# A state-space layer and a mixture of experts in one kernel: the first batch's rows spread by selector matmuls, gates read from PSUM, step sizes formed by GpSimd

## What was changed

For the first batch, TensorE spreads delta to the 16 states: a matmul of a 0/1 selector (`sel`, a new input) with 32 rows of delta fills the PSUM bank, ScalarE takes the exponential in place. The first four groups do so in f32, the others in two f32r terms (`xhi`, `xlo`). The first quad of dx is spread in the same way and multiplied by a copy of B in SBUF; the other seven quads of dx still go by HBM. Delta of the first batch is neither stored nor loaded, and the loads of the shared expert's weights and of x start later. Delta and dx of the later batches are formed by GpSimd. ScalarE makes no copy of g: g stays in its PSUM bank, where VectorE reads it for all eight gates (steps `v0` to `v7`), and GpSimd has no gates. Stores of delta and dx are cut into 32 partitions each, and the tables are set anew.

```diff
 BANK = {"down0": 0, "dp": 1, "z0": 2, "z1": 1, "down1": 0, "turn0": 2, "turn1": 1, "back0": 1, "back1": 2,
-        "logits": 0, "C": 1, "g0": 2, "u0": 0, "tokens": 1, "g1": 2, "u1": 0, "g2": 1, "u2": 2, "ranks": 0,
-        "g3": 1, "u3": 2, "g4": 0, "u4": 1, "g5": 2, "u5": 0, "g6": 1, "u6": 2, "g7": 0, "u7": 1}
+        "logits": 0, "C": 1, "x0": 0, "x1": 2, "x2": 0, "x3": 2, "tokens": 1, "ranks": 0}
+BANK |= {f"g{i}": 2 - i % 2 for i in range(NI)} | {f"u{i}": 0 for i in range(NI)}
...
-TENSOR_AT = {0: ["down0.2", "dp"], 1: ["down0.3", "z0"], 2: ["z1"], 3: ["down1.0"],
-             4: ["turn0", "turn1", "down1.1"], 5: ["down1.2"], 6: ["down1.3"], 11: ["back0", "back1"],
-             14: ["logits", "C", "g0"], 15: ["u0"], 16: ["tokens", "g1"], 17: ["u1"], 18: ["g2"], 19: ["u2"],
-             20: ["ranks", "g3"], 21: ["u3"], 22: ["g4"], 23: ["u4"], 24: ["g5"], 25: ["u5"], 26: ["g6"],
-             27: ["u6"], 28: ["g7"], 29: ["u7", "B"], 30: ["down0.0"], 31: ["down0.1"]}
-VECTOR_AT = {3: ["down0"], 4: ["turn0", "turn1"], 6: ["delta"], 7: ["down1"], 8: ["dx"], 12: ["back0", "back1"],
-             16: ["u0"], 17: ["tokens", "first"], 18: ["u1", "second"], 20: ["u2", "ex"], 21: ["ranks", "rows"],
-             22: ["u3"], 24: ["u4"], 26: ["u5"], 28: ["u6"], 30: ["u7"]}
-POOL_AT = {5: ["rstd"], 17: ["g0"], 19: ["tok"], 21: ["g2"], 22: ["scatter0"],
-           23: ["scatter1"], 24: ["scatter2"], 25: ["g4"], 26: ["scatter3"], 27: ["scatter4"], 28: ["scatter5"],
-           29: ["g6", "scatter6"], 30: ["scatter7"]}
-TENSOR_0 = {10: ["dp"], 11: ["z0", "z1"], 20: ["C"], 29: ["B"]}
-SCALAR_0 = {10: ["dp"], 11: ["z0", "z1"], 15: ["log"], 21: ["C"]}
-VECTOR_0 = {15: ["delta"], 17: ["dx"]}
-POOL_0 = {}
+TENSOR_AT = {0: ["down0.2", "dp"], 1: ["down0.3", "z0"], 2: ["z1"], 3: ["turn0", "turn1"], 4: ["down1.0"],
+             5: ["down1.1"], 6: ["down1.2"], 7: ["down1.3"], 8: ["back0", "back1"], 10: ["logits"], 11: ["C", "g0"],
+             12: ["tokens", "u0"], 13: ["g1"], 14: ["u1"], 15: ["g2"], 16: ["u2"], 17: ["ranks", "g3"], 18: ["u3"],
+             19: ["g4"], 20: ["u4"], 21: ["g5"], 22: ["u5"], 23: ["g6"], 24: ["u6"], 25: ["g7"], 26: ["u7"],
+             29: ["B", "down0.0"], 30: ["down0.1"]}
+VECTOR_AT = {3: ["down0"], 4: ["turn0", "turn1"], 9: ["down1"], 10: ["back0", "back1"], 13: ["tokens", "first"],
+             14: ["u0", "second"], 15: ["v0"], 16: ["u1"], 17: ["v1"], 18: ["u2", "ranks"], 19: ["ex", "v2"],
+             20: ["rows", "u3"], 21: ["v3"], 22: ["u4"], 23: ["v4"], 24: ["u5"], 25: ["v5"], 26: ["u6"], 27: ["v6"],
+             28: ["u7"], 29: ["v7"]}
+POOL_AT = {5: ["rstd"], 7: ["delta"], 9: ["dx"], 17: ["tok"], 21: ["scatter0"], 22: ["scatter1"], 23: ["scatter2"],
+           24: ["scatter3"], 25: ["scatter4"], 26: ["scatter5"], 27: ["scatter6"], 28: ["scatter7"]}
+TENSOR_0 = {7: ["dp"], 11: ["z0", "z1"], 20: ["C"], 29: ["B"]}
+SCALAR_0 = {9: ["dp"], 12: ["z0"], 13: ["z1"], 14: ["log"], 22: ["C"]}
+POOL_0 = {16: ["delta"], 18: ["dx"]}
...
+            def spread(dst, n, parts):
+                dt, k, q = n // 16, n // 4 % 4, n % 4
+                r = slice(32 * q, 32 * q + 32)
+                for t, (which, rows) in enumerate(parts):
+                    mm = nc.tensor.matmul(dst[:, :], which[r, k, :], rows[r, dt, :], start=(t == 0),
+                                          stop=(t == len(parts) - 1))
+                return mm
+            def expand(n):
+                if n == 0:
+                    pe.wait_ge(first["delta"], 1)
+                elif n == 4 or n == 16:
+                    pe.wait_ge(first_lo, n // 16 + 1)
+                if n >= 3:
+                    pe.wait_ge(scanned, n - 2)
+                parts = [(sel, rel_0)] if n < 4 else [(sel_r, xhi), (sel_r, xlo)]
+                spread(da[n % 3], n, parts).then_inc(expanded, 1)
...
+            expand(0)
+            pe.wait_ge(first["dx"], 1)
+            for q in range(4):
+                w = fill(0, f"x{q}")
+                filled_by(spread(w, q, [(sel, lnt)]), 0, f"x{q}")
+                if q < 2:
+                    expand(q + 1)
             for b in range(NB):
                 if b == 1:
                     pe.wait_ge(const_ready, SETUP_ACT)
                     pe.wait_ge(dconst, SETUP_DVE)
                     pe.wait_ge(down_in, 16)
                 for n in range(NG):
+                    if b == 0 and n > 2:
+                        expand(n)
...
-                    if i == 0:
-                        se.wait_ge(sums_out, 16 * (m + 1))
                     if i >= 2:
-                        se.wait_ge(gated_ready[i % 2], NI // 2 * m + i // 2)
-                    act_(gh[:, i % 2, :], w[:, :], ACT.Copy, scale=0.5)
-                    drained_by(act_(th[:, i % 2, :], w[:, :], ACT.Tanh, scale=0.5), m, name)
+                        drain_of(se, m, f"u{i - 2}")
+                    elif m > 0:
+                        drain_of(se, m - 1, f"u{i + NI - 2}")
+                    act_(th[:, i % 2, :], w[:, :], ACT.Tanh, scale=0.5).then_inc(th_ready, 1)
...
+            act_(bb[:, :], b_p[:, :], ACT.Copy).then_inc(bb_ready, 1)
+            act_(ex[:, :], col("alog")[:, 0:TT], ACT.Exp)
             se.wait_ge(dconst, SCAN_DVE)
             for b in range(NB):
                 for n in range(NG):
                     k, q = (NG * b + n) // 4, n % 4
-                    wide_is_in(se, 0, k, q)
-                    if NG * b + n >= 3:
+                    decay = da[(NG * b + n) % 3][:, :]
+                    if b == 0:
+                        se.wait_ge(expanded, n + 1)
+                        delta = decay
+                    else:
+                        wide_is_in(se, 0, k)
                         se.wait_ge(scanned, NG * b + n - 2)
-                    act_(da[(NG * b + n) % 3][:, :], wide[0][k % RING][:, q, :], ACT.Exp,
-                         scale=aneg[:, n:n + 1]).then_inc(decay_ready, 1)
+                        delta = wide[0][k % RING][:, q, :]
+                    act_(decay, delta, ACT.Exp, scale=aneg[:, n:n + 1]).then_inc(decay_ready, 1)
+                    if b + n == 0:
+                        prep(0, "C")
+                        act_(sel_r[:, :, :], sel[:, :, :], ACT.Copy).then_inc(first_hi, 1)
+                    if b == 0 and n < DT:
+                        se.wait_ge((first["delta"], delta_ready)[n], 1)
+                        act_(xhi[:, n, :], rel_0[:, n, :], ACT.Copy).then_inc(first_hi, 1)
...
-                if name == "delta":
-                    ve_.wait_ge(z_log, m + 1)
-                    tt(out=rel[:, :, :], in0=rel[:, :, :], in1=lnt[:, :, :], op=ALU.add).then_inc(delta_ready, 1)
-                else:
-                    ve_.wait_ge(delta_ready, m + 1)
-                    ve_.wait_ge(x_in, 16 * (m + 1))
-                    tt(out=lnt[:, :, :], in0=rel[:, :, :], in1=xT[:, :, m * L:(m + 1) * L],
-                       op=ALU.mult).then_inc(dx_ready, 1)
             def drive(k):
                 b = k // NQ
                 ve_.wait_ge(b_ready, b + 1)
-                for q in range(4) if k == 0 else (None,):
-                    wide_is_in(ve_, 1, k, q)
-                    at_ = wide[1][k % RING][:, :, :] if q is None else wide[1][0][:, q:q + 1, :]
-                    wide_b = b_p[:, :].unsqueeze(1).to_broadcast([P, 4 if q is None else 1, L])
-                    tt(out=at_, in0=at_, in1=wide_b, op=ALU.mult).then_inc(bx_ready, 4 if q is None else 1)
-                    if q is not None:
-                        scan(0, q)
+                wide_is_in(ve_, 1, k)
+                at_ = wide[1][k % RING]
+                wide_b = b_p[:, :].unsqueeze(1).to_broadcast([P, 4, L])
+                tt(out=at_[:, :, :], in0=at_[:, :, :], in1=wide_b, op=ALU.mult).then_inc(bx_ready, 8 if k == 1 else 4)
+            def drive_first(q):
+                ve_.wait_ge(bb_ready, 1)
+                w = filled(ve_, 0, f"x{q}")
+                drained_by(tt(out=wide[1][0][:, q, :], in0=w[:, :], in1=bb[:, :], op=ALU.mult), 0, f"x{q}")
             def scan(b, n):
                 ve_.wait_ge(decay_ready, NG * b + n + 1)
-                ve_.wait_ge(bx_ready, NG * b + n + 1)
+                if NG * b + n < 4:
+                    drain_of(ve_, 0, f"x{n}")
...
-                    if i % 2 and m < LAST:
-                        gate(m, i)
+                elif name[0] == "v":
+                    i = int(name[1:])
+                    drain_of(ve_, m, f"u{i}")
+                    w = filled(ve_, m, f"g{i}")
+                    drained_by(nc.vector.scalar_tensor_tensor(out=act[:, i, :], in0=w[:, :], scalar=0.5,
+                                                              in1=act[:, i, :], op0=ALU.mult, op1=ALU.mult),
+                               m, f"g{i}")
...
-                elif name[0] == "g":
-                    i = int(name[1:])
-                    drain_of(po, m, f"u{i}")
+                elif name == "delta":
+                    po.wait_ge(z_log, m + 1)
```

(131 more changed lines are left out.)

51 lines of the change are left out of this document (29 added, 22 removed).

## What the kernel has to compute

```python
# x: (4, 512, 256); L = 512 steps, 256 channels, 16 states
def attn(x):
    xp = x @ W_x.T                                   # delta_p (64), B (16), C (16)
    delta = softplus(delta_p @ W_dt.T + b_dt)        # (b, l, 256)
    A_bar = exp(delta[..., None] * A)                # (b, l, 256, 16)
    Bx = delta * B * x
    h[t] = A_bar[t] * h[t - 1] + Bx[t];  y[t] = sum_n h[t] * C[t]
    return y + x * D
def ffn(x):                                          # T = 2048 tokens
    top2 of x @ router_w, softmax over the two
    combined = sum over the two of score * ((silu(g) * u) @ w2[e]),  g, u = split(x @ w1[e])
    shared = (silu(x @ w_gate) * (x @ w_up)) @ w_down
    return combined + shared
x = layernorm(x + attn(x));  x = layernorm(x + ffn(x))
```

## Where the time went without the edit

| | |
|---|---|
| time, median of 3 runs | 699.65 us (699.29 to 700.82) |
| the profiled execution | 699.05 us, its span 697.2 us |
| busy: PE, DVE, ACT, POOL | 475.8, 437.5, 252.9, 296.5 us |
| first and last start of a scan (L820, x128) | 36.6 and 402.6 us |
| 160 to 260 us: DVE busy, DMA share, moved | 91.79 us, 0.95, 226 GB/s |
| 440 to 697 us: PE busy, granted clock | 224.88 us, 0.95 |
| moved by DMA | 112.31 MB |
| chain that ended last | PE 27% of the span, DMA 3% |

### Its profile

One profiled execution on the slowest core, in us unless ns is written; L12 is line 12 of the kernel. 1 busy time (PEld: TensorE's weight loads), 2 busy tenths in 40 slices (PEclk: granted clock), 3 DMA queues, 4 the chain that ended last, 5 costly groups with the idle time before them and its releaser, 6 DMA issues. The chain is left out here.

```text
span 697.2 us, 7916 instructions
## 1 busy us (share of the span) xinstructions
PE 475.8 (68%) x2062; PEld 329.4 (47%) x2062; DVE 437.5 (63%) x577; ACT 252.9 (36%) x424; POOL 296.5 (43%) x254
## 2 busy tenths in 40 slices
PE   5014022524868849478576888999999999999930
PEld 1001000111434534245343566787888888888820
DVE  0147099689799897999999963883333333333304
ACT  3313154354433554332543334542322223222203
POOL 0025057457358665478655840601332322323223
PEclk9999555665898977997886989999999999999985
DMA  2494998799999799789997266462333333333236
GB/s 62 130 291 159 286 234 255 190 225 232 249 224 240 177 242 239 200 193 233 241 275 182 69 262 235 123 196 38 54 49 52 54 54 52 49 53 47 32 54 209
DMA packets 41354, 112.31 MB, mean 161 GB/s; under 512 B 9424, under 2 KB 25808, under 8 KB 32080
## 3 DMA queue, kind: packets, MB, share of 16 engines
q1 hardware_dynamic: 34160, 102.46, 56.4%
q0 software_dynamic: 7152, 9.34, 8.5%
HBM read 94.06 MB, written 19.05 MB: 162 GB/s over the span
## 5 line engine op out<-in xcount | busy, mean ns | idle before, releaser
L1153 POOL TENSOR_TENSOR hc<-h,cc 128x512 f32<-128x512 f32 x128 | 167.7, 1323 | 185.2 <-DVE h L820 176.7
L820 DVE TENSOR_TENSOR_SCAN h<-bank,wide_dx 128x512 f32<-128x512 f32 x128 | 151.3, 1211 | 9.8 <-ACT bank L700 6.4
L1170 POOL DMA_INDIRECT acc_rows<-ob,lst x39 | 60.4, 1548 | 162.3 <-ACT ob L762 156.5
L700 ACT ACTIVATE bank<-wide_delta,aneg 128x512 f32<-128x512 f32 x128 | 86.6, 690 | 110.0 <-DVE h L820 80.1
L566 PE MATMUL bank<-w,xbT 128*128 x468 | 117.3, 400 | 1.7 <-DVE xbT L1046 1.0
L457 PE MATMUL bank<-hc,pack 128*32 128x512 f32 x256 | 44.1, 769 | 91.7 <-POOL hc L1153 74.9
L810 DVE TENSOR_TENSOR wide_dx<-wide_dx,bank 128x2048 f32<-128x2048 f32 (+1 forms) x35 | 73.0, 2085 | 51.8 <-DMA wide_dx<-delta_rows 51.8
L566 PEld LDWEIGHTS bank<-w,xbT 128*128 128x128 f32 x468 | 85.0, 188 | 18.6 <-issue 2.2
L586 PE MATMUL bank<-w,aT 128*128 x312 | 73.8, 379 | 1.7 <-DVE aT L1062 1.7
L1056 DVE TENSOR_TENSOR ab<-bank,sg 128x512 f32<-128x512 f32 x39 | 26.9, 691 | 74.7 <-PE bank L566 71.3
L518 PE MATMUL bank<-wd,act 128*128 128x256 f32 x256 | 67.1, 420 | 9.1 <-DVE gh L922 4.4
(11 more groups left out here) (132 smaller groups left out, 557.1 us busy)
## 6 DMA issues: line engine op xcount, KB each, us to landing
wide_delta<-delta_rows SPq DMA_DIRECT2D x31, 1024.0 KB, 15.5
wide_dx<-delta_rows SPq DMA_DIRECT2D x31, 1024.0 KB, 16.2
w<-in_w SPq DMA_DIRECT2D x6, 1024.0 KB, 10.7
xb<-slots SPq DMA_DIRECT2D x39, 128.0 KB, 2.1
w_raw<-in_w SPq DMA_DIRECT2D x8, 512.0 KB, 5.0
xT<-in_xT SPq DMA_DIRECT2D x4, 512.0 KB, 5.5
delta_rows<-rel SPq DMA_DIRECT2D x8, 256.0 KB
delta_rows<-lnt SPq DMA_DIRECT2D x8, 256.0 KB
```

The source lines that it names most:

```text
L700: act_(da[(NG * b + n) % 3][:, :], wide[0][k % RING][:, q, :], ACT.Exp, scale=aneg[:, n:n + 1]).then_inc(decay_ready, 1)
L820: nc.vector.tensor_tensor_scan(out=h[:, n % 4, :], data0=da[(NG * b + n) % 3][:, :], data1=wide[1][(NG * b + n) // 4 % RING][:, n % 4, :], ...
L1153: po.tensor_tensor(out=hc[:, n % 8, :], in0=h[:, n % 4, :], in1=cc[:, b % 2, :], op=ALU.mult).then_inc(hc_ready, 1)
L1170: po.indirect_dma_start(out=acc_d, in_=ob[:, i % 2, :], in_offset=None, compute_op=ALU.add, out_offset=bass.IndirectOffsetOnAxis(ap=lst[:, ...
```

## Forecast, written ahead of the run

VectorE's scans bound the kernel until about 405 us (DMA in the first batch), then TensorE's expert blocks. 699.65 - 40 - 9 = 650.65, say 651 us, 8 times in 10 between 640 and 667.

## On the chip

The edit saved 7.1% of the run time.

The changed kernel takes 650.0 us (median of 4 runs, 646.36 to 651.23) against 699.47 us before (4 runs, 695.67 to 700.82): a ratio of 0.929, 95% interval 0.924 to 0.935.

A forecast was written before the change was run, and what follows sets the result against it.

The forecast's parts named there:

- main mechanism: Until about 405 us the kernel follows VectorE's scans, so bringing the last scan forward reaches the end nearly whole.
- 40 us for the first batch: First batch, DMA-limited: about 9.5 MB less traffic, so the second batch starts near 97 us, 40 us gained.
- 9 us for the other three: Other three batches, VectorE-limited: 9 us counted of 14 us from gates, dx and delta.
- a tail better by 1 us: Tail: may give 1 us, not counted in the sum.
- The start: First batch: dx ready at 22.4 us; selector matmul, copy and 0.7 us exponential put the first scan near 26 us.
- Stalls of the first batch: First batch: 8 us, as freed banks pass TensorE at a low clock, then ScalarE, and weight loads compete.
- the low clock: First batch: TensorE's low clock, which freed banks must pass, as one reason for the 8 us of stalls.
- The feared form: First batch: three-bank round exceeds two scans, over 3 us each; with held gate banks later, about 705 us; slower 0.03.
- 14 us from VectorE's instructions: Other three batches: gates 2.8 us less a batch; dx, 1.2 us, and delta, about 1.5 us, leave VectorE twice.
- The discount for the DMA: Other three batches: 9 of 14 us counted, since DMA would have to exceed 226 GB/s at share 0.95.
- The split: Other three batches: the 14 us divided into gates, 2.8 us a batch, and dx 1.2 and delta 1.5 us, twice.
- the price: Other three batches: g's bank is held until VectorE has read it, a reason to count 9 of 14 us.

## Afterwards

### Why the time came out as forecast, with three terms off

The forecast was 651 us and the measured 650.0. Its main mechanism was right, but its terms were less exact than its sum, and that the sum came out to 1 us is luck. It was put together from 40 us for the first batch and 9 us for the other three; a tail better by 1 us was named as possible and not counted.

**The first batch is bound by traffic, and spreading delta on TensorE takes the traffic away.** This is the main cause. Forecast: the second batch starts near 97 us, 40 us sooner; measured 99.95 us, 37.3 us sooner. With the first batch changed in this way and the gates, delta and dx of the later batches as before, the kernel took 659.67 us, 40 of the 49 us gained. With 8 MB of unused loads put back into the changed kernel it took 676.34 us: the first batch was as long as before the change (103.5 us from the first scan to the second batch, 74.4 in the changed kernel, 100.6 before), the DMA engines were 0.97 busy at 239 GB/s and VectorE's waits for dx rose from 2.6 to 29.9 us. Of these waits the last 7.48 us stood behind a queue of issues that waited for the loads of x. The forecast's reading was simpler than the trace, though. It took 0.92 of busy engines over a stretch of 100 us for a steady limit, while from 52 to 62 us they were 0.33 busy and SyncE's queue of issues stood for the loads of x. When those loads were moved behind later quads in the kernel before, the fourth quad came 16 us sooner and the kernel took 704.2 us all the same, the wait having moved to later quads and to the second batch's first. There the queue stood again, 16.84 us ahead of the second batch's loads, so that run did not rid the kernel of the stand; but its eighth quad, whose loads went out ahead of it, came only 4.0 us sooner than before. So traffic is what the greater part of the gain hangs on. An order without any stand was not tried; from that run's last wait for dx, 12.06 us, it is estimated to bring 7.4 us.

**The start.** Forecast near 26 us for the first scan, measured 25.5 us against 36.6. The round through HBM, for which VectorE had waited 13.4 us, gave way to a selector matmul. These 11.1 us are part of the 37.3 and come from the shorter way, not from the limit of traffic: nothing that the first scan reads is loaded back any more.

**Stalls of the first batch, the first term off.** Forecast 8 us; VectorE was idle for 13.1 of the 75.25 us (62.19 busy). The round of scan, TensorE, ScalarE fits under two scans as long as both are free; where it broke it was mostly for other work in an engine's order. The first is the projection for the next batch (L440, 3.73 us at a granted clock of 1.00, which is 2.4 GHz): the spreading matmuls behind it start 3.7 us late and a scan waits 2.84 us. The next is the second projection (L447, 3.78 us from 48.58 us), and a scan waits 2.52 us. The largest is ScalarE's logarithm with its two table loads. The forecast gave the low clock as a reason; the first of these breaks came at the full clock. TensorE and ScalarE of the changed kernel:

```profile
39.67 3.73 PE L440 MATMUL bank<-xT,pack 128*96 128x512 f32 x4
43.33 0.68 PE L538 MATMUL bank<-xhi,sel_r 32*128 32x512 f32 x3
```

```profile
57.54 1.10 ACT L671 ACTIVATE lnt<-lnt 128x1024 f32<-128x1024 f32 x1
58.66 1.28 ACT L673 ACT_TABLE_LOAD   x1
59.95 1.06 ACT L673 ACTIVATE lnt<-lnt 128x1024 f32<-128x1024 f32 x1
61.02 1.28 ACT L747 ACT_TABLE_LOAD   x1
62.32 1.81 ACT L747 ACTIVATE bank<-bank,aneg 128x512 f32<-128x512 f32 x3
```

These 4.7 us from one exponential to the next are the 4.09 us wait of the scan at 63.01 us. The feared form, over 3 us for each scan, did not come.

**Batches 2 to 4, the second term off.** The forecast summed 14 us from VectorE's instructions and counted only 9, as the DMA would have to go beyond 226 GB/s at a share of 0.95, and held banks would cost. Measured were 14.1 us. The discount for the DMA was wrong: over the three batches it went from 214 to 226 GB/s, its share from 0.88 to 0.92, and VectorE's waits for dx fell from 7.0 to 2.6 us. That the undiscounted 14 us were met is again luck: VectorE's work fell by 19.7 us and its idle time rose by 5.6. The work fell further than by the gates, delta and dx because the small routing instructions, in other places of the new tables, took 4.1 us less, 21.7 in place of 25.8. The idle time rose because of a wait for the router's logits from TensorE, 8.9 us, that was not there before. It belongs to the new tables and not to the held banks: in the kernel with gates from SBUF and the same tables it was 9.8 us. The split was off as well: with delta and dx back on VectorE the three batches took 8.4 us more, where their instructions had been put at 5.4 us. VectorE's gate from SBUF took 2.03 us on average in the scans (0.76 to 3.60), with GpSimd at work, and 0.78 us on average in the tail (0.68 to 0.99), where GpSimd was busy 15.8 of 61.1 us; from PSUM it takes 0.67 us in the scans and 0.69 us in the tail. The Trainium skill, "SBUF — State Buffer", section "Who interferes with whom", says that a VectorE instruction with two SBUF inputs contends with a GpSimd one that reads SBUF, while one with at most one SBUF input, outside the two-port modes, does not. These traces agree, 2.03 against 0.78 us for one form and 0.67 against 0.69 us for the other.

**The tail, the third term off.** The tail is the stretch from the last scan to the first expert matmul. The forecast counted nothing for it, 1 us better at most; measured 3.6 us worse. The forecast named the price, that g's bank is held until VectorE has read it, and looked for it only in the scans. In the tail TensorE sets the end: busy 57.58 of its 64.70 us, before 55.81 of 61.10. So half of the 3.6 us is waiting and half is work that was still to be done when the scans ended. Its waits: 5.78 us for the first held bank, where before it had waited 3.11 us for ScalarE and 0.82 us for VectorE. Two kernels that differ in the gates only, from PSUM or from SBUF, had tails of 66.1 and 60.2 us, so the gates are the cause. How much of it is the held bank stays open: with the first gate formed ahead of the routing the tail was 65.0 us, and the wait had moved to the second gate's bank and the third's.

The errors were +2.7 us in the first batch, -5.1 us in batches 2 to 4, +3.6 us in the tail and -0.2 us in the experts. Together they are 1.0 us, the 49 us of the forecast against the 48.0 of the spans: they nearly cancel.

### What to carry to other kernels

When an engine spreads rows by going out to HBM and back, count the bytes of the stage: a selector matmul into the PSUM bank that is to be filled anyway took 9.7 MB and 37 us out of this one, 11 of them by the shorter way to the first scan, at the price of an in-order TensorE and ScalarE in the loop, whose other work then shows as stalls. A wait of one transfer proves no cause: move its load and see whether the wait goes or only moves. An operand that is left in PSUM to spare a copy turns the reader's place in its own order into the release of a bank, and is paid where TensorE sets the pace, here some 6 us in the tail. When a change also moves side steps to other places, keep a run that moves them alone: here every kernel with the new tables had a wait of 7 to 10 us that was not forecast, and no run had the tables alone.

### What the runs showed of the hardware

- Loads that spread one row to 16 partitions moved 221 to 239 GB/s with the DMA engines over 0.95 busy (221 at 1.02 from 34 to 44 us and 239 at 0.97 over the first batch, both with the 8 MB put back; the weight loads are in the latter), while the stretch in which the plain weight loads ran beside them reached 321 GB/s at 0.94:

```profile
64.00:71.00 7.00, 2.60 (x12) 0.53 (x10) 1.00 (x1) 2.42 (x4) 2.81 (x3) 0.90 0.94 321
...
88.00:100.00 12.00, 3.94 (x10) 0.70 (x10) 11.00 (x9) 7.21 (x8) 4.94 (x4) 0.50 1.02 230
```

  A busy share near 1 therefore does not say how many bytes can move: here 230 and 321 GB/s stand at shares of 1.02 and 0.94, with different loads under way.
- GpSimd formed delta or dx of a batch (128x1024) in 2.35 us, against VectorE's 1.20 to 2.17 us. No scan waited for it; only SyncE's stores of the rows did, 18.2 us in all.
